# A state-space stage: both heads' exponents clamped on ScalarE, the square on GpSimd, three stage orders changed

### What does this kernel compute?

```python
dA = dt_c * A                                   # never positive
cum = jnp.cumsum(dA, axis=2)
diff = cum[:, :, :, None, :] - cum[:, :, None, :, :]
mask = i[:, None] >= i[None, :]
decay = jnp.exp(jnp.where(mask, diff, -jnp.inf))
scores = einsum(C_c, B_c) * decay * dt_c
Y_diag = einsum(scores, x_c)                    # within a chunk
Y_off = einsum(C_c, prev_states, exp(cum))      # from earlier chunks
hidden = (Y_diag + Y_off + D_param * x) * silu(gate)
var = mean(hidden * hidden)                     # over 4096 columns
out = (hidden * rsqrt(var + EPS) * norm_w) @ out_proj_w
```

### What was edited?

The first head's row factors become the same as the second's, so both differences come out negated, both pass Relu and then Exp with scale -1, and the `pick`/`later` matmul and its constants go. The square of `h` moves from ScalarE to GpSimd as a multiplication. The orders of the stages on TensorE, ScalarE, VectorE and GpSimd are changed: on TensorE `transposes` now stands ahead of `difference_first`, and `y_diag` ahead of `project_out`; `h_low` on GpSimd has lag 6 in place of 5.

```diff
--- before.py
+++ after.py
@@ -699,8 +699,6 @@
         own = sb("own", [P, 2, 2, P], F32R)
         other = sb("other", [P, 2, 2, SEQ], F32R)
         flags = sb("flags", [P, CPB, P])
-        later = sb("later", [P, CPB, P], F32R)
-        pick = sb("pick", [P, P], F32R)
         m_t = sb("m_t", [P, R, 2, SEQ])
         er = sb("er", [P, R, SEQ - P])
         y = sb("y", [P, 2, SEQ])
@@ -763,7 +761,7 @@
             def cum_rows(k, j):
                 r, b, pair = j % 2, j // 2, 2 * k + j % 2
                 if isinstance(k, int) and k == 0 and j < 2:
-                    sp.wait_ge(rows_set, 9)
+                    sp.wait_ge(rows_set, 6)
                 wait(sp, d_ready, 2 * (N(k, j) - 2))
                 heads = rows_d[bass.ds(2 * pair, 2), b, :, :]
                 sp.dma_start(other[0:2, r, :, :].bitcast(F32), heads.rearrange("e s t -> s e t")).then_inc(other_in[r], 16)
@@ -802,9 +800,7 @@
                 pe.wait_ge(own_in[r], 16 * (4 * k + j // 2 + 1))
                 pe.wait_ge(other_in[r], 16 * (4 * k + j // 2 + 1))
                 wait(pe, m_ready, 2 * (n - 1) + e)
-                if e == 0:
-                    pe.matmul(pd[:, :], pick[:, :], later[:, :, :].rearrange("p c t -> p (c t)"), start=True, stop=False)
-                pe.matmul(pd[:, :], own[:, r, e, :], other[:, r, e, :], start=(e == 1), stop=True).then_inc(d_ready, 1)
+                pe.matmul(pd[:, :], own[:, r, e, :], other[:, r, e, :], start=True, stop=True).then_inc(d_ready, 1)
 
             def difference_first(k, j):
                 decay_difference(k, j, 0)
@@ -866,8 +862,8 @@
                                          [wo_hi[:, e, :]], [wo_lo[:, e, :]], seeded=(e == 1 or c % 2 == 1), more=(e == 0))
                 last.then_inc(out_done, 1)
 
-            pipeline(pe, (project_x, 0), (difference_first, 2), (y_off, 4), (project_gate, 0), (states, 3), (transposes, 2),
-                     (difference_second, 2), (project_out, 6), (y_diag, 3))
+            pipeline(pe, (project_x, 0), (transposes, 2), (difference_first, 2), (y_off, 4), (project_gate, 0), (states, 3),
+                     (difference_second, 2), (y_diag, 3), (project_out, 6))
 
         @block.scalar
         def _(act):
@@ -899,10 +895,9 @@
 
             def decay(k, j, e):
                 act.wait_ge(d_ready, 2 * N(k, j) - 1 + e)
-                if e == 1:
-                    act.activation(pd[:, :], pd[:, :], ACT.Relu).then_inc(relu_done, 1)
-                    act.wait_ge(relu_done, N(k, j))
-                act.activation(pd[:, :], pd[:, :], ACT.Exp, scale=(1.0, -1.0)[e]).then_inc(exp_done, 1)
+                act.activation(pd[:, :], pd[:, :], ACT.Relu).then_inc(relu_done, 1)
+                act.wait_ge(relu_done, 2 * N(k, j) - 1 + e)
+                act.activation(pd[:, :], pd[:, :], ACT.Exp, scale=-1.0).then_inc(exp_done, 1)
 
             def decay_first(k, j):
                 decay(k, j, 0)
@@ -930,14 +925,8 @@
                 wait(act, out_done, n - 2)
                 act.activation(h_hi[:, j % 2, :], h[:, j % R, :], ACT.Copy).then_inc(h_hi_done, 1)
 
-            def squares(k, j):
-                n = N(k, j)
-                act.wait_ge(h_ready, n)
-                wait(act, acc_done, n - 2)
-                act.activation(sq[:, j % 2, :], h[:, j % R, :], ACT.Square).then_inc(sq_done, 1)
-
-            pipeline(act, (decay_first, 2), (split_high, -1), (out_weights_high, 0), (conv_first, 0), (squares, 6),
-                     (h_high, 5), (first_state, 3), (decay_second, 2), (gate, 0), (conv_silu, 1))
+            pipeline(act, (decay_first, 2), (split_high, -1), (out_weights_high, 0), (conv_first, 0), (h_high, 5),
+                     (first_state, 3), (decay_second, 2), (gate, 0), (conv_silu, 1))
 
         @block.vector
         def _(dve):
@@ -1027,18 +1016,13 @@
 
             dve.memset(own[:, :, :, :].bitcast(F32), 0.0).then_inc(rows_set, 1)
             dve.wait_ge(rows_set, 1)
-            for e in range(2):
-                dve.memset(own[0:2, :, e, :].bitcast(F32), (1.0, -1.0)[e]).then_inc(rows_set, 1)
-            dve.tensor_copy(pick[:, :], ident[:, :]).then_inc(rows_set, 1)
-            dve.wait_ge(flags_done, 2)
-            dve.tensor_copy(later[:, :, :], flags[:, :, :]).then_inc(rows_set, 1)
-            dve.wait_ge(flags_done, 5)
+            dve.memset(own[0:2, :, :, :].bitcast(F32), -1.0).then_inc(rows_set, 1)
+            dve.wait_ge(flags_done, 3)
             for r in range(2):
                 for e in range(2):
-                    dve.tensor_scalar(other[:, r, e, :], flags[:, :, :].rearrange("p c t -> p (c t)"), (1.0, -1.0)[e], None,
-                                      ALU.mult).then_inc(rows_set, 1)
-            pipeline(dve, (off_term, 4), (scores_first, 2), (split_low, -1), (out_weights_low, 0), (conv_taps, 0),
-                     (recurrence, 3), (scores_second, 2), (add_out, 6), (x_times_dt, 2), (direct_term, 3))
+                    dve.tensor_copy(other[:, r, e, :], flags[:, :, :].rearrange("p c t -> p (c t)")).then_inc(rows_set, 1)
+            pipeline(dve, (x_times_dt, 2), (off_term, 4), (scores_first, 2), (split_low, -1), (out_weights_low, 0), (conv_taps, 0),
+                     (direct_term, 3), (scores_second, 2), (recurrence, 3), (add_out, 6))
 
         @block.gpsimd
         def _(pool):
@@ -1070,23 +1054,24 @@
                 pool.tensor_tensor(h_lo[:, j % 2, :], h[:, j % R, :], h_hi[:, j % 2, :].bitcast(F32), ALU.subtract)\
                     .then_inc(h_lo_done, 1)
 
+            def squares(k, j):
+                n = N(k, j)
+                pool.wait_ge(h_ready, n)
+                wait(pool, acc_done, n - 2)
+                pool.tensor_tensor(sq[:, j % 2, :], h[:, j % R, :], h[:, j % R, :], ALU.mult).then_inc(sq_done, 1)
+
             def add_squares(k, j):
                 pool.wait_ge(sq_done, N(k, j))
                 wait(pool, acc_done, N(k, j) - 1)
                 pool.tensor_tensor(sq_acc[:, j // 2, :], sq_acc[:, j // 2, :], sq[:, j % 2, :], ALU.add).then_inc(acc_done, 1)
 
             pool.memset(flags[:, :, :], 0.0).then_inc(flags_done, 1)
-            pool.wait_ge(flags_done, 1)
-            pool.affine_select(out=flags[:, :, :], in_=flags[:, :, :], compare_op=ALU.is_ge, fill=MASKED, base=0,
-                               pattern=[[0, CPB], [1, P]], channel_multiplier=-1).then_inc(flags_done, 1)
-            pool.wait_ge(rows_set, 5)
-            pool.memset(flags[:, :, :], 0.0).then_inc(flags_done, 1)
             for part in range(2):
-                pool.wait_ge(flags_done, part + 3)
-                pool.affine_select(out=flags[:, :, :], in_=flags[:, :, :], compare_op=ALU.not_equal, fill=-1.0,
+                pool.wait_ge(flags_done, part + 1)
+                pool.affine_select(out=flags[:, :, :], in_=flags[:, :, :], compare_op=ALU.not_equal, fill=1.0,
                                    base=-2 - part * CPB, pattern=[[-1, CPB], [0, P]], channel_multiplier=1)\
                     .then_inc(flags_done, 1)
-            pipeline(pool, (gated, 5), (add_squares, 7), (x_to_state, 3), (add_terms, 4), (h_low, 5))
+            pipeline(pool, (h_low, 6), (gated, 5), (x_to_state, 3), (add_terms, 4), (squares, 6), (add_squares, 7))
 
 
 def mamba_output_phase(nc, x_dram, gate_dram, out_acc, sq_acc, x, x1_dram):
```

### What did one profiled run look like?

How to read it: one execution, slowest core, us unless ns; L and a number is a source line. 1 busy time by engine, 2 the same in 40 slices (tenths; PEclk the granted TensorE clock), 3 DMA queues, 4 the chain that set the end, 5 groups by cost and what they waited for, 6 DMA issues and landing times. The chain is left out here.

```text
span 2138.6 us, 43385 instructions
## 1 busy us (share of the span) xinstructions
PE 1915.8 (90%) x12992; PEld 1615.6 (76%) x12992; DVE 1505.6 (70%) x3056; ACT 1451.9 (68%) x2595; POOL 750.7 (35%) x721
## 2 busy tenths in 40 slices
PE   5996299999999999999999982899999399999997
PEld 4885278888888888888888872666665288888886
DVE  5334678899988889898888975568667366545454
ACT  4334289999999999999999971678768144322222
POOL 0001047777777777777777781000000000000000
PEclk9999599999999999999999995899999699999999
DMA  3000311111111111111111104222222154323131
GB/s 99 10 20 18 102 32 46 40 45 42 43 44 35 45 40 42 44 45 45 35 38 42 36 17 134 54 45 41 58 43 39 42 163 126 92 60 93 59 93 59
DMA packets 125696, 117.84 MB, mean 55 GB/s; under 512 B 51216, under 2 KB 97296, under 8 KB 125456
## 3 DMA queue, kind: packets, MB, share of 16 engines
q1 hardware_dynamic: 117168, 108.50, 19.1%
q10 hardware_dynamic: 8448, 8.39, 1.2%
HBM read 92.43 MB, written 11.80 MB: 49 GB/s over the span
## 5 line engine op out<-in xcount | busy, mean ns | idle before, releaser
L964 DVE SCALAR_TENSOR_TENSOR ssm_y<-ssm_px,ssm_prm,ssm_y 128x511 f32<-128x511 f32 (+2 forms) x384 | 286.7, 747 | 14.9 <-ACT ssm_y L885 5.9
L328 ACT ACTIVATE moe_h_hi<-moe_h 128x512 fp32r<-128x512 f32 x96 | 60.6, 632 | 222.7 <-DVE moe_h L381 222.7
L1070 POOL TENSOR_TENSOR ssm_h_lo<-ssm_t,ssm_h_hi 128x512 fp32r<-128x512 f32 x128 | 165.6, 1294 | 102.1 <-ACT ssm_h_hi L931 102.1
L982 DVE SCALAR_TENSOR_TENSOR ssm_m_t<-ssm_pd,cb_m 128x512 f32<-128x512 f32 x256 | 175.5, 685 | 13.9 <-ACT ssm_pd L905 11.2
L1058 POOL TENSOR_TENSOR ssm_t<-ssm_t 128x384 f32<-128x384 f32 x128 | 129.5, 1012 | 122.2 <-DVE ssm_t L1018 122.2
L1076 POOL TENSOR_TENSOR sq_acc<-sq_acc,ssm_sq 128x512 f32<-128x512 f32 x128 | 165.7, 1295 | 0.1
L905 ACT ACT_TABLE_LOAD x128 | 164.2, 1283 | 2.3
L892 ACT ACT_TABLE_LOAD x127 | 162.9, 1283 | 2.2
L1064 POOL TENSOR_TENSOR ssm_t<-ssm_t,ssm_sg 128x512 f32<-128x512 f32 x128 | 164.0, 1282 | 0.1
L1531 ACT ACTIVATE at_pe_<-at_sc,at_nm 128x128 f32<-128x128 f32 (+3 forms) x256 | 136.3, 546 | 40.5 <-DVE at_nm L1613 36.9
L905 ACT ACTIVATE ssm_pd<-ssm_pd 128x512 f32<-128x512 f32 x256 | 149.0, 582 | 7.9 <-PE ssm_pd L807 2.4
(11 more groups left out here) (303 smaller groups left out, 6063.4 us busy)
## 6 DMA issues: line engine op xcount, KB each, us to landing
ssm_er<-ecum SPq DMA_DIRECT2D x256, 96.0 KB, 2.7
at_stack<-at_split SPq DMA_DIRECT2D x192, 64.0 KB, 2.3
moe_wb<-w_tok SPq DMA_DIRECT2D x64, 192.0 KB, 2.8
ssm_w_raw<-in_w_xg SPq DMA_DIRECT2D x16, 512.0 KB, 3.6
moe_wb<-w_tok SPq DMA_DIRECT2D x64, 128.0 KB, 3.0
ssm_wo_raw<-in_w_out SPq DMA_DIRECT2D x16, 257.0 KB, 3.1
moe_wb<-w_tok SPq DMA_DIRECT2D x64, 64.0 KB, 2.5
moe_w_raw<-in_f_gate SPq DMA_DIRECT2D x12, 256.0 KB, 2.8
```

The lines of the kernel that those rows point to most:

```text
L964: dve.scalar_tensor_tensor(y[:, j % 2, i:SEQ], px[:, 0:SEQ - i], prm[:, j, 3 - i:4 - i], y[:, j % 2, i:SEQ], ALU.mult, ALU.add).then_inc(t ...
L982: dve.scalar_tensor_tensor(m_t[:, j % R, e, :], pd[:, :], 1.0, cb_m[:, c:c + CPB, :].rearrange("p c i -> p (c i)"), ALU.min, ALU.mult)\
L1070: pool.tensor_tensor(h_lo[:, j % 2, :], h[:, j % R, :], h_hi[:, j % 2, :].bitcast(F32), ALU.subtract)\
```

### What were the times without the change?

| what | us |
|---|---|
| median of the timed runs | 2140.96 |
| the profiled execution, its own time | 2140.31 |
| its span in the trace | 2138.6 |
| busy between 500 and 700 us: TensorE, ScalarE, VectorE, GpSimd | 200.00, 192.50, 179.91, 143.86 |
| granted TensorE clock in that stretch | 1.00 |
| one slot: `project_x` starts (first L48 matmul of `ssm_px`) | 753.40, then 761.23 |
| in that slot: the L806 matmul of `pick` starts, then the L807 matmul | 754.89, 755.12 |
| mean of one square on ScalarE (L937) and of one L1076 addition on GpSimd, ns | 627, 1294 |
| start to start of the square and the next copy (L937, L931) | 757.99, 758.51 |
| before the state-space stage, ScalarE: L558 (Abs) starts, runs 1.04; a table load for L560 (Exp) starts | 212.35, 213.41 |

### What was expected?

The first head's chain was to bound the slot: 7.70 us of TensorE work plus 1.21 us standing still gives 8.91 us, 1.08 more, 138 us over 128 slots; likeliest 2275 us, 8 times in 10 between 2215 and 2305.

### Did it help?

The kernel now needs 6.0% more time.

The changed kernel takes 2269.33 us (median of 4 runs, 2266.87 to 2271.96) against 2141.18 us before, measured beside it: a ratio of 1.0599 (95% interval 1.058 to 1.0617), 128 us more. Its profiled execution took 2266.87 us, with a span of 2265.1 us.

What follows compares the result with a forecast made beforehand.

Steps and rivals of the forecast that it cites:

- That the Relu triggers no load of its own: ScalarE, first head: like the Abs at 212.35 us, Relu triggers no load, so Exp's table load slips behind it.
- The window between the two differences: First head's chain, difference matmul through Relu, load, Exp and scores: 4.18 us until the second difference may start.
- TensorE's work per slot: State-space stage: dropping the mask matmul frees 0.23 us, one more matmul type change costs 0.10, leaving 7.70 us.
- The plain slot: State-space stage: TensorE stands still for 1.21 us, so a slot takes 8.91 us, 1.08 more than before.
- All 128 slots alike: State-space stage: the 1.08 us more per slot was applied to all 128 slots, giving 138 us.
- ScalarE's idle behind the Silu: End of ScalarE's slot: transposes ahead of the difference wait for the Silu, so ScalarE idles about a microsecond.
- The square's move fits on GpSimd: Moving the square trades 0.52 us of ScalarE for the new Relu; GpSimd's extra 1.3 us fit.
- The way to the other side: Exp's table loaded ahead of the Relu, TensorE sets the slot at 7.70 us: about 2125 us; chance of faster 0.12.

Runs made afterwards that it cites:

- the clamp alone: The kernel before with no mask matmul and a Relu for the first head too, square on ScalarE and orders as before: 2200.7 us, ratio 1.0272.

### Why was the prediction right, and where its steps were off?

The main cause is the table load. The first head's exponent used to go straight into Exp, and ScalarE loaded Exp's table before it waited for the difference, so the 1.28 us were hidden. A Relu ahead of the Exp takes the wait first and leaves the load behind it, between the Relu and the Exp, on the chain that TensorE's second difference waits for. With an Exp of one column put ahead of the wait, which only moves the load, the kernel fell from 2269.33 to 2152.08 us: 117 of the 128 us. With the mask matmul put back and the first Relu taken out instead it fell to 2170.42 us, and with the clamp alone in the old kernel the time rose from 2140.05 to 2200.7 us.

- **That the Relu triggers no load of its own.** Right. It was read from an Abs elsewhere in the kernel, which ran without a load though the next Exp needed one. In the changed kernel the Relu ends at 755.40 us and the load starts at 755.42. The Trainium skill says the same in "ScalarE: Activation LUTs", "Table sets: the hidden batching unit": relu, copy, identity and abs are in every set. The trace agrees: 128 of 128 loads for the first head's Exp stand on the Exp's line.
- **The window between the two differences, predicted 4.18 us.** Right in kind, mis-sized: this is the time from the start of the first difference matmul until the second may start, and it measured 3.77 us. The latency from the difference to the Relu was taken as 0.75 us from a place where ScalarE still had other work ahead; where it really waits it is 0.52 us. From Exp to the scores it was 0.78 us with VectorE busy and is 0.62 us with VectorE waiting.
- **TensorE's work per slot, predicted 7.70 us.** Right in size: with the load hidden by the one-column Exp TensorE has hardly a gap (198.36 of 200 us busy), and a plain slot, one without a weight split, takes 7.64 us. The saved mask matmul is real; the window eats it.
- **The plain slot, predicted 8.91 us.** It measured 8.48 us, 0.65 us above before, not 1.08. That follows from the window: 7.64 us of work and the 0.82 us by which the window (3.77 us) exceeds TensorE's work in it (2.95 us).
- **All 128 slots alike.** Wrong. Three slots in eight also split weights on VectorE, ahead of the convolution's taps; TensorE waits for the split and the taps, and these and the slot behind them took 9.70, 8.59, 9.19 and 8.62 us. That adds 35 us, and the end of the stage another 4.7. With the load hidden 23 of the 35 us are still there, so most of them are not owed to the late Exp but to the rest of the change. The prediction had neither term, and they fill 40 us of what the too long plain slot had put in (0.43 us times 128 is 55 us). Its terms add up to 2279 us, of which it made 2275. So it came close to 2269 us by luck in the sizes, two errors that offset each other, on top of the right cause.
- **ScalarE's idle behind the Silu, predicted about a microsecond.** Right in size: 0.98 us in a plain slot of the changed kernel. It comes from TensorE's new order, in which the transposes need that Silu and stand ahead of the difference. But it is slack, not a cost of its own: from the second difference to the next first one the changed kernel takes 4.73 us, and 4.70 with the load hidden, where ScalarE is busy for 196.88 of 200 us.
- **The square's move fits on GpSimd.** Right for the changed kernel: leaving the square out altogether gives 2265.07 us, 4 us less, hardly beyond the spread of the runs. It takes 1.04 us there, not 1.3. In other orders it can be dear: with TensorE's and VectorE's old orders, moving the square to GpSimd together with GpSimd's new order costs 43 us (2243.46 against 2200.7), in the slot with the output split (42 us over its 16 rounds).
- **The way to the other side: should the table be loaded ahead of the Relu after all, 2125 us.** With such a load put in, the kernel took 2152 us, with the predicted plain slot. The 2125 us left out the splitting slots and the longer end of the stage, and so it is no gain at all: 0.5% slower than before.

The new orders and the square without the clamp cost 30 us, the clamp without them 61 us; together they cost 128 us, 37 us above the sum. By the traces, counting only up to the next phase's first matmul, it is 29, 52 and 126 us, 45 above the sum. This fits two effects on one chain: the orders take the transposes (0.35 us) out of TensorE's work behind the first difference and so leave less to cover the load, which over 128 slots is 45 us; the plain slot bears it out, as the clamp adds 0.6 us to it within the new orders (7.88 to 8.48) and about 0.25 us in the old ones (7.83 to about 8.08). That reading is argued from the timelines; no run moves the transposes alone.

### What carries over to other kernels?

A cheap activation function put ahead of an expensive one moves the table load behind the wait of the cheap one: look not at how many loads there are but at what each stands behind, and if it lies on a chain, a one-column activation of the expensive function ahead of the wait brings it forward for 0.2 us. Latencies for a new chain are to be read where the engine that receives really waited; taken from a busy place they come out too long (0.75 against 0.52 us here). And a loop whose slots are not alike needs its special slots costed one by one: here four in eight carried 35 us, and 23 of them stayed when the load was hidden.

### What did the runs show of the hardware?

- The table switch between Silu's and Exp's sets cost 1.29 us from the start of the load to the start of the Exp (755.42 to 756.71), and the load started 0.02 us behind the end of the activation ahead of it. The Trainium skill gives "~1283 ns" for the load and about 1380 ns more for a drain ("ScalarE: Activation LUTs", "What ACT_TABLE_LOAD costs"). The load's length agrees with the trace (1283 ns); a drain of that size is not to be seen around it, and for this sum the trace decides.
- VectorE's split of the output weights (both inputs in SBUF, 128x256) took 477 ns each with the clamp alone in the old kernel, 664 ns in the kernel before, 1054 ns in the changed kernel, 664 ns again in the changed kernel with the square left out, and 1278 ns with the old orders of TensorE and VectorE. The instruction is the same in all; what differs is what GpSimd does beside it. The 48 splits beside which the traces between 400 and 1200 us have no GpSimd instruction took 469 to 480 ns, and those next to the addition to `sq_acc` and the subtraction for `h_lo` up to 1514 ns. Not every overlap draws one out: with the table loaded ahead the first of the two splits took 475 to 481 ns beside GpSimd, the second about 1260. GpSimd's addition to `sq_acc` was drawn out as well, in the changed kernel from a median of 1284 to as much as 1744 ns. The scores, with one input in PSUM, stayed at 682 to 690 ns. The Trainium skill, "GPSIMD Engine Reference", "1. Specifications", says that GpSimd shares its SBUF interfaces with VectorE and that instructions with two SBUF inputs contend; the trace agrees. That relieving one such instruction only moved the contention to another (959 to 1208 ns), with 4 us of gain, was not expected.
- In the kernel with the old orders of TensorE and VectorE a wait of TensorE of about 1.9 us was followed by a stretch with a granted clock of 0.50 (1.2 in place of 2.4 GHz) in twelve of 15 cases, as from 713.9 to 717.3 us behind the wait that ended at 712.89. In it the 16 matmuls of `y_diag` took 1.98 us in place of 1.09, and the slot took 11.6 to 11.8 us in place of 10.2.
